# First attention of a two-layer block: another order for VectorE's work within a batch

## The diff under test

In VectorE's `batch`, four calls take another place; no instruction is added, removed or resized, and no other engine's list changes. `queries_max(b, 0)` comes ahead of the low part of the next batch's rows (`norm_T0`); `maxima(b, 2)` comes ahead of the second normalising of the batch before; `stats(b + 2)`, six instructions on the rows two batches ahead, comes ahead of `norm_T1` and `hidden(b, 3)` rather than behind them.

```diff
             def batch(b, final):
                 t = b - 1
+                queries_max(b, 0)
                 if not final:
                     norm_T0(b + 1)
-                queries_max(b, 0)
                 gate_out(t)
                 out_T(t)
@@
                 if b >= 2:
                     router(t - 1, 6)
+                maxima(b, 2)
                 normalise(t, (xn1_even, xn1_odd)[t % 2], mv1, rs1, rs1_sb, xn1_sb)
-                maxima(b, 2)
                 queries_max(b, 2)
                 heads_out(b, 1)
                 hidden(b, 2)
+                if b + 2 < NB:
+                    stats(b + 2, st0, mv0, ve0, st0_sb, mv0_sb, ve0_sb)
                 norm_T1(t, banks[0][:, :])
                 hidden(b, 3)
                 if final:
                     dve.wait_ge(sh_hi, 1)
                     lo(sh_l[:], raw[:, 0, 0:KD * 2 * HE], sh_h[:]).then_inc(sh_lo, 1)
-                if b + 2 < NB:
-                    stats(b + 2, st0, mv0, ve0, st0_sb, mv0_sb, ve0_sb)
                 maxima(b, 3)
                 queries_max(b, 3)
```

## The program it belongs to

```python
x = L0_attn_x                                 # (8, 256, 256)
xn = _layernorm(x, axis=-1)
s = _L0_attn_ref(xn, L0_attn_W_qkv, L0_attn_W_o)
g = _silu(_L0_ffn_ref(xn, L0_ffn_W1, L0_ffn_W2, L0_ffn_W3))
x = x + s * g
xn = _layernorm(x, axis=-1)                   # input of the second layer and of its router
s = _L1_attn_ref(xn, ...)
g = _silu(_L1_ffn_ref(xn, ...))               # 16 experts, 4 for each row, and a shared one
x = x + s * g

def _L0_attn_ref(x, W_qkv, W_o):              # 16 heads of 16
    ...
    attn = jnp.einsum('bhqd,bhkd->bhqk', q, k) / math.sqrt(HEAD_DIM)
    attn = attn + alibi_bias(seq_len, N_HEADS)[None] + causal_mask(seq_len)[None, None]
    attn = jax.nn.softmax(attn, axis=-1)
    y = jnp.einsum('bhqk,bhkd->bhqd', attn, v)
    y = y.transpose(0, 2, 1, 3).reshape(bsz, seq_len, n_embd)
    return jnp.einsum('bsd,de->bse', y, W_o)

def _L0_ffn_ref(x, W1, W2, W3):               # 256 -> 1024 -> 256
    hidden = jax.nn.silu(up_gate) * up_lin
    hidden = fwht(hidden)
    return jnp.einsum('bsh,dh->bsd', hidden, W2)
```

## Baseline

| | us |
|---|---|
| median of 3 runs | 1249.67 (1247.97 to 1250.04) |
| profiled execution | 1248.96 |
| its span in the trace | 1247.2 |
| TensorE (PE) busy | 1195.5 (96%) |
| VectorE (DVE) busy | 845.9 (68%) |
| ScalarE (ACT) busy | 601.9 (48%) |
| GpSimd (POOL) busy | 498.9 (40%) |

### Its profile

How to read it: one execution, slowest core, us unless ns; L and a number is a source line. 1 busy time by engine, 2 the same in 40 slices (tenths; PEclk the granted TensorE clock), 3 DMA queues, 4 the chain that set the end, 5 groups by cost and what they waited for, 6 DMA issues and landing times.

```text
span 1247.2 us, 26623 instructions
## 1 busy us (share of the span) xinstructions
PE 1195.5 (96%) x9930; PEld 1048.9 (84%) x9930; DVE 845.9 (68%) x1691; ACT 601.9 (48%) x1353; POOL 498.9 (40%) x489
## 2 busy tenths in 40 slices
PE   4999999999988999999999999999999999999997
PEld 3788888888877777777789999999999999999996
DVE  3656777777677334434478888887887767777686
ACT  3444434444433455555545455554555455556443
POOL 0322334434444100000076776677664534454442
PEclk8999999999999999999999999999999999999999
DMA  6645335524739333333221111011010100000001
GB/s 205 249 162 178 109 115 204 190 74 162 241 133 374 95 107 103 105 106 103 79 91 38 50 33 60 26 65 31 26 60 1 35 1 1 1 1 1 1 27 43
DMA packets 65918, 114.93 MB, mean 92 GB/s; under 512 B 7937, under 2 KB 36481, under 8 KB 64385
## 3 DMA queue, kind: packets, MB, share of 16 engines
q1 hardware_dynamic: 59648, 96.45, 22.9%
q0 software_dynamic: 6144, 16.79, 4.1%
HBM read 48.85 MB, written 60.16 MB: 87 GB/s over the span
## 4 chain that ended last, share of the span: by engine, by line
PE 82%; DVE 6%; issue 5%; POOL 2%; ACT 2%; DMA 1%; SPq 1%; POOLq 0%; ACTq 0%; DVEq 0%
PE bank L837 8%; PE six L854 6%; PE bank L916 5%; PE bank L914 5%; PE bank L915 5%; PE six L955 5%; PE bank L992 2%; PE bank L990 2%; PE bank L991 2%; PE bank L927 2%; PE bank L926 2%; PE bank L928 2%; PE six L956 2%; PE bank L464 2%; PE six L979 2%
## 5 line engine op out<-in xcount | busy, mean ns | idle before, releaser
L1834 DVE TENSOR_TENSOR sq<-xs 128x512 f32<-128x512 f32 x128 | 131.1, 1024 | 39.3 <-ACT xs L1336 39.3
L2056 POOL TENSOR_TENSOR rstd<-msq,half_pow 128x8 f32<-128x8 f32 x64 | 105.9, 1655 | 96.0 <-DVE msq L1841 94.0
L1317 ACT ACTIVATE pT<-six,rstd 128x256 f32<-128x256 f32 x128 | 60.8, 475 | 169.0 <-PE six L956 169.0
L2068 POOL TENSOR_TENSOR pT<-pT,tri_mul 128x512 f32<-128x512 f32 x64 | 81.9, 1279 | 142.8 <-ACT pT L1365 142.8
L1981 POOL TENSOR_TENSOR hid_l<-hid,hid_h 128x256 fp32r<-128x256 f32 x64 | 50.4, 788 | 160.1 <-ACT hid_h L1092 160.0
L837 PE MATMUL bank<-experts,xT 128*128 x316 | 109.8, 470 | 0.8 <-ACT xT L1261 0.8
L914 PE MATMUL bank<-bw_h,xT1h 128*128 128x512 f32 x256 | 105.6, 413 | 0.8 <-ACT v L1341 0.8
L1405 DVE TENSOR_TENSOR yT1l<-six,yT1h 128x512 fp32r<-128x512 f32 x64 | 44.3, 692 | 84.7 <-ACT yT1h L1370 84.7
L916 PE MATMUL bank<-bw_l,xT1h 128*128 128x512 f32 x256 | 100.3, 392 | 0.0
L915 PE MATMUL bank<-bw_h,xT1l 128*128 128x512 f32 x256 | 99.9, 390 | 0.0
L2059 POOL TENSOR_TENSOR qn<-xs,rstd 128x256 f32<-128x256 f32 x128 | 91.4, 735 | 5.0
(11 more groups left out here) (315 smaller groups left out, 3820.8 us busy)
## 6 DMA issues: line engine op xcount, KB each, us to landing
cells_scratch<-zeros SPq DMA_DIRECT2D x8, 4352.0 KB, 16.5
xg<-cells_scratch SPq DMA_DIRECT2D x79, 128.0 KB, 2.0
cells_scratch<-y SPq DMA_DIRECT2D x79, 128.0 KB, 1.7
experts<-pack_experts_dram SPq DMA_DIRECT2D x16, 608.0 KB, 10.5
raw<-pack_attn_dram SPq DMA_DIRECT2D x8, 1024.0 KB, 5.0
qkA<-qkc SPq DMA_DIRECT2D x64, 64.0 KB, 2.4
w_full<-pack_w_dram SPq DMA_DIRECT2D x2, 1024.0 KB, 7.0
out_dram<-x_all SPq DMA_DIRECT2D x8, 256.0 KB, 2.1
```

The source lines that it names most:

```text
L1834: dve.tensor_tensor(out=sq[:, tt, :], in0=x_qk, in1=x_qk, op=ALU.mult).then_inc(sq_sb, 1)
L2056: pool.tensor_tensor(out=rstd[:, r, :], in0=msq[:, r, :], in1=half_pow[:], op=ALU.pow).then_inc(rstd_sb, 1)
```

## Measured

New time over old: 0.989, so faster.

The changed kernel takes 1235.11 us (median of 4, 1234.86 to 1235.36) against 1249.43 us before (median of 4, 1247.97 to 1250.04): a ratio of 0.989 with a 95% interval of 0.9878 to 0.9902, so 14.3 us less. The profiled execution took 1234.86 us, its span 1233.1 us. The forecast was 1241 us, 8.4 us less, with a range from 1238 to 1246 us.

What follows compares the result with a forecast made beforehand. TensorE was taken to bound the first layer and what follows. Waits of 9.6 + 1.2 = 10.8 us, less about 2 us for surfacing waits, left 8.8 us: 1249.7 - 8.8 = about 1241 us, between 1238 and 1246.

Steps and rivals of the forecast that it cites:

- Which waits go: First layer, TensorE: waits for VectorE's maxima (9.6 us in 11 waits) and queries (1.2 us), nearly all expected to go.
- all three places: In a batch: first group's queries (0.26 us wait), third group's maxima (0.52 us), statistics ahead of fourth group's maxima (longest 1.4 us).
- the moved work costs nothing where it goes: VectorE: queries and statistics fit its waits for ScalarE (1.91 and 2.90 us); normalised rows about 1.3 us later cost nothing.
- some 2.1 us: VectorE: length of the statistics two batches ahead, to move into its 2.90 us wait for ScalarE.
- The feared case: Late statistics delay router's logits about 1 us a batch; with later normalising this gives 1253 us; chance of slower 0.04.
- I take off about 2 us for small waits that surface once TensorE runs ahead.: First layer, TensorE: about 2 us deducted from the 10.8 us gain for newly surfacing small waits, leaving 8.8 us.
- The wait for GpSimd's low part: TensorE's wait for GpSimd's low part of the hidden block, 0.8 us, the example given of small waits that surface.
- 9.6 + 1.2 = 10.8 us: First layer, TensorE: waits for maxima (9.6 us) plus queries (1.2 us), nearly all claimed to go.
- the 8.8 us that the forecast's sum left: Whole kernel: gain left from 10.8 us after taking off about 2 us for surfacing waits.
- TensorE also bounds what follows, so the gain should reach the end.: Behind the first layer: TensorE is the bound there too, so the 8.8 us gain should reach the kernel's end.

## Review

### Why the forecast had the right cause and too small a gain

The forecast was 1241 us, 8.4 us less than the 1249.4 us before, between 1238 and 1246 us; the kernel took 1235.1 us, 14.3 us less, below that range. The main cause of the gain is the one that was forecast: in the first layer TensorE, which bounds it, no longer stops for VectorE's maxima and queries. Of 11.3 us of printed waits for them, 0.5 us is left, and between a mark ahead of the changed code and the last product of the layer's feed-forward network TensorE takes 302.2 us instead of 315.2 us.

- **Which waits go.** Right, in all three places. With the queries moved alone TensorE gained 1.0 us by the end of batch 6, with the third group's maxima alone 5.2 us, with the statistics alone 6.8 us; together 13.0 us, against 12.9 us for the whole change.
- **That the moved work costs nothing where it goes.** Right. The statistics fit into VectorE's wait for ScalarE, which shrank from 2.90 to 1.69 us, and the normalising was not missed. The "some 2.1 us" of the statistics had in it an addition to 128x2 values that took 1.06 us and takes 0.17 us at the new place, so that they now take 1.3 us; the forecast didn't see this, and didn't need it. The feared case, statistics that hold up the router's logits, appeared in no batch.
- **"I take off about 2 us for small waits that surface once TensorE runs ahead."** This step failed. The only wait that surfaced was 0.13 us a batch where the first group's product waits for the router, 0.65 us in five batches; it has no printed idle time. Moving two small router steps out of its way gave that time back, and the kernel took 1234.1 us. The wait for GpSimd's low part, which the forecast named, stayed at the same 0.8 us. The deduction was too large by 1.35 us.
- **The sum "9.6 + 1.2 = 10.8 us" took the printed idle time for the cost of a wait.** This step was mis-sized. (The 9.6 us leave out a wait of 0.5 us at 97 us, which went too, and count 0.5 us in batch 7 that stayed; it is luck that these cancel.) A matmul is drawn 0.28 us long but its successor starts 0.12 us behind it, and idle time is counted from the drawn end. With delays of one, two and three reductions put ahead of the maxima, TensorE lost 0.13, 0.71 and 1.31 us where 0, 0.49 and 1.09 us were printed. Eleven waits for maxima went, at 0.22 us more each, and five for queries, at about 0.07 us more: 2.8 us, which the forecast's sum had at nothing.
- **These terms close the account of the layer**: the 8.8 us that the forecast's sum left, 2.0 us that should not have been taken off, 2.8 us beyond the printed times, less 0.65 us of new waits, is 12.95 us, against 12.9 us measured.
- **"TensorE also bounds what follows, so the gain should reach the end."** Right: behind the layer's last product both kernels take 870.3 to 870.8 us, in every profile.
- **What the forecast did not have: TensorE's clock in batch 7.** In two of four profiles of the kernel before, a stretch at half speed follows the 1.36 us wait of batch 7 and costs 1.5 us (316.7 us rather than 315.2). It appeared in no kernel in which the third group's maxima had been moved. On average over the profiles that is 0.8 us more of gain. Another 0.3 us is the mean difference of the starts, 60.6 us over four profiles and 60.4 us over three, and is chance. Behind the layer the changed kernel is on average 0.2 us slower. 12.9 + 0.8 + 0.3 - 0.2 = 13.8 us, the difference of the mean spans of these profiles; the medians differ by 14.3 us, and the executions of the kernel before alone scatter by 2.1 us.

What stays open: the kernel with the queries alone was 2.4 us faster by its times (interval 1.1 to 3.4 us), while its account gives 1.0 us. Its one profile had the earliest start of all, 58.95 us, and the half-speed stretch in batch 7; one profile doesn't say how its other executions started.

### What to carry to other kernels

On an engine that is nearly always busy, price a wait by the starts of the instructions on either side, against the same pair where there was no wait, not by the printed idle time; here the waits that went were printed as 10.8 us and had cost 13.6. On the engine that serves it, put what the bound engine waits for first, and put work that nobody waits for into its own waits for a third engine; but look at what filled such a hole before moving it out, since an opened hole of 0.85 us cost more than the move gave. Don't take off a lump sum for waits that might surface: look for the next-latest operand of each step that moves earlier.

### What the runs showed of the hardware that was not expected

- The last maxima of batch 0 in one and the same program were transposed at 59.70 to 61.47 us in four profiles. The latest had TensorE at half speed until 37.8 us, the earliest until 34.5 us; two with the same clock up to there lie 1.1 us apart, where VectorE's low part of a weight took 3.34 us in one and 1.73 us in the other.
- A wait of 1.36 us at the end of a stretch in which TensorE was busy for 8.42 of 11.00 us was followed by a stretch at half speed in four of six profiles, at a cost of 1.5 us, about as much again as the wait. In the four profiles of the kernel before, the two losses came instead of one another, for no cause that a run shows: early starts (59.7 and 60.1 us) with the stretch in batch 7, late starts (61.3 and 61.5 us) without it, so that the four spans lie within 0.8 us.
- One of the statistics' instructions, adding a constant to 128x2 values, took 0.60, 0.67 and three times 1.06 us in batches 1 to 5 of the kernel before, and 0.17 us at its new place in each. In four of the five it ended 0.02 to 0.04 us behind an instruction of GpSimd (192.37 and 192.34 us in batch 3). The cast of the slots to 128x8 integers took 0.68 us and ended likewise at 179.48 us, GpSimd's at 179.45 us; it took 0.17 us at 350.35 us, although GpSimd computed its root just then (349.88 to 350.60 us). No run moved GpSimd's work away, so the cause stays open.
